# Attention kernel: the key groups' weights made on VectorE, and the heads copied ahead of the exponential

**Trace summary.** The page is one execution under the profiler, slowest core; times in us unless marked ns, Lnnn a source line. Parts: engine busy times, 40 slices in busy tenths (PEclk is TensorE's granted clock), DMA queues, the critical chain, the costliest instruction groups (busy, mean ns, idle before and its releaser), DMA issues.

```text
span 2150.7 us, 34945 instructions
## 1 busy us (share of the span) xinstructions
PE 2015.6 (94%) x11815; PEld 1283.7 (60%) x11903; DVE 1804.1 (84%) x3204; ACT 1599.2 (74%) x3122; POOL 586.7 (27%) x1704
## 2 busy tenths in 40 slices
PE   4888999999999999999999999999999999999976
PEld 1555566665666666665666666666566666666642
DVE  4887898898898888898888888989888888888834
ACT  3887787778777778878677887777777877788620
POOL 0011132332223332332222322232222233323332
PEclk9999999999999999999999999999999999999987
DMA  2798887776788777886677888886668887778800
GB/s 68 143 173 159 153 157 155 145 138 123 138 156 150 146 147 152 150 154 133 123 138 150 157 152 154 152 150 135 123 128 152 152 147 142 147 148 146 156 23 15
DMA packets 1083173, 297.47 MB, mean 138 GB/s; under 512 B 1068156, under 2 KB 1070684, under 8 KB 1082996
## 3 DMA queue, kind: packets, MB, share of 16 engines
q1 hardware_dynamic: 1081268, 294.78, 73.1%
q10 hardware_dynamic: 1728, 0.46, 0.1%
HBM read 18.35 MB, written 8.39 MB: 12 GB/s over the span
## 4 chain that ended last, share of the span: by engine, by line
PE 47%; DVE 21%; ACT 17%; issue 10%; POOL 5%; DMA 1%; ACTq 0%; DVEq 0%; POOLq 0%
PE psS L978 14%; DVE probs L724 9%; PE ps L1083 7%; ACT probs L463 7%; PE psO L996 5%; PE psO L997 5%; PE psO L998 5%; ACT split L474 4%; DVE split L734 4%; PE ps L1034 3%; PE ps L1024 2%; PE ps L1079 2%; ACT y L501 2%; POOL rsm L308 1%; DVE zg L832 1%
## 5 line engine op out<-in xcount | busy, mean ns | idle before, releaser
L463 ACT ACTIVATE probs<-psS,nb,sc 128x1024 f32<-128x1024 f32 x512 | 614.0, 1199 | 251.0 <-DVE probs L724 250.5
L734 DVE SCALAR_TENSOR_TENSOR split<-probs,weight,split 128x1024 f16<-128x1024 f32 x512 | 675.2, 1319 | 92.2 <-ACT split L474 86.3
L724 DVE TENSOR_SCALAR_CACHE_REDUCE probs<-psS,nsc 128x1024 bf16<-128x1024 f32 x512 | 655.1, 1280 | 101.3 <-PE psS L978 94.2
L474 ACT ACTIVATE split<-probs,weight 128x1024 f16<-128x1024 f32 x512 | 586.1, 1145 | 88.5 <-POOL weight L339 87.4
L996 PE MATMUL psO<-turned_p,vh 128*128 128x256 f16 x2048 | 559.5, 273 | 23.7 <-ACT zg L481 23.7
L997 PE MATMUL psO<-turned_p,vh 128*128 128x256 f16 x2048 | 559.2, 273 | 0.0
L998 PE MATMUL psO<-turned_p,vl 128*128 128x256 f16 x2048 | 559.0, 273 | 0.0
L978 PE MATMUL psS<-kh,qh 128*128 128x512 f16 x1024 | 305.7, 380 | 10.9 <-ACT probs L463 7.4
L978 PE MATMUL psS<-kh,ql 128*128 128x512 f16 x1024 | 305.5, 380 | 0.0
L978 PE MATMUL psS<-kl,qh 128*128 128x512 f16 x1024 | 305.5, 380 | 0.0
L1083 PE MATMUL ps<-zg,ew_s 128*128 128x512 f32 x512 | 268.1, 606 | 11.7 <-DVE zg L832 9.3
(11 more groups left out here) (175 smaller groups left out, 2333.0 us busy)
## 6 DMA issues: line engine op xcount, KB each, us to landing
h<-x_in SPq DMA_DIRECT2D x32, 256.0 KB, 3.8
turned_p<-split SPq DMA_TRANSPOSE x512, 4.3
tt<-x_in SPq DMA_DIRECT2D x32, 256.0 KB, 3.8
out<-ob SPq DMA_DIRECT2D x32, 256.0 KB, 3.0
ew_s<-expert_w SPq DMA_DIRECT2D x1, 512.0 KB
wkv_s<-l_wkvT SPq DMA_DIRECT2D x1, 128.0 KB
bkv_s<-l_bkv_rows SPq DMA_DIRECT2D x1, 128.0 KB
turned_p<-c_sel SPq DMA_DIRECT2D x1, 96.0 KB
```

What stands on the lines that cost most here:

```text
L463: nc.scalar.activation(probs[:, k % RP, :], bank("scores", k), ACT.Exp, scale=sc[:, :], bias=nb[:, t % 2, g:g + 1], accum_out=rowsum[:, t ...
L474: nc.scalar.activation(split[:, k % RH, 0, :], probs[:, k % RP, :], ACT.Copy, scale=weight[:, t % 2, g:g + 1]).then_inc(high_split, 1)
L724: v.tensor_scalar(probs[:, k % RP, 0:KG // 2].bitcast(bf16), bank("scores", k), nsc[:, :], None, ALU.mult, ALU.min, accum_out=nb[:, t % 2, ...
L734: v.scalar_tensor_tensor(split[:, k % RH, 1, :], probs[:, k % RP, :], weight[:, t % 2, g:g + 1], split[:, k % RH, 0, :], ALU.mult, ALU.sub ...
```

**Timings so far.**

| what | before |
|---|---|
| median of 3 runs | 2152.53 us (2152.06 to 2152.56) |
| profiled execution: its time / its span | 2152.65 us / 2150.7 us |
| TensorE matmul busy | 2015.6 us (94%) |
| VectorE busy | 1804.1 us (84%) |
| ScalarE busy | 1599.2 us (74%) |
| GpSimd busy | 586.7 us (27%) |
| chain that ended last | PE 47%; DVE 21%; ACT 17%; issue 10%; POOL 5% |

**Task.**

```python
q = jnp.einsum('bhwc,cd->bhwd', h, Wq) + bq      # h: group-normalised x
k = jnp.einsum('bhwc,cd->bhwd', h, Wk) + bk
v = jnp.einsum('bhwc,cd->bhwd', h, Wv) + bv
scores = jnp.einsum('bnc,bmc->bnm', qf, kf) * C ** (-0.5)
attn = jax.nn.softmax(scores, axis=-1)           # over 4096 keys
o = jnp.einsum('bnm,bmc->bnc', attn, vf)
o = jnp.einsum('bnc,cd->bnd', o, Wo) + bo
x = x + o
...
# layer 1, per token: layer norm, linear windowed attention (residual),
# layer norm, router, softmax, the best 2 of 8 experts (residual)
```

**Change tried.** The weights of the four key groups were made by GpSimd, in the slot behind the join of the sums, ahead of that slot's other work. They are now made by VectorE, directly behind the reciprocal that they need. In ScalarE's order of a slot, the copy of `psO` moves from behind the exponential to the place between the split and the exponential.

```diff
# GpSimd
-            def part_weights(t):
-                p = t % 2
-                pool.wait_ge(inverse_made, t + 1)
-                nc.gpsimd.tensor_scalar(weight[:, p, :], rescale[:, p, :], inverse[:, p:p + 1], PTOP, ALU.mult,
-                                        ALU.mult).then_inc(weights_made, 1)
...
             for slot in range(END):
-                if slot - 1 in TOTAL_AT:
-                    part_weights(TOTAL_AT[slot - 1])
                 if slot in TOTAL_AT:
                     join_sums(TOTAL_AT[slot])
# ScalarE
             for slot in range(END):
                 if slot - DELAY in SCORE_AT:
                     split_high(*SCORE_AT[slot - DELAY])
+                if slot in HEADS_AT:
+                    copy_heads(HEADS_AT[slot])
                 if slot in SCORE_AT:
...
                     store_centred(CENTRE_AT[slot])
-                if slot in HEADS_AT:
-                    copy_heads(HEADS_AT[slot])
# VectorE
                 dve.wait_ge(total_made, 3 * t + 3)
                 p = t % 2
                 v.reciprocal(inverse[:, p:p + 1], total[:, p:p + 1]).then_inc(inverse_made, 1)
+                dve.wait_ge(inverse_made, t + 1)
+                v.tensor_scalar(weight[:, p, :], rescale[:, p, :], inverse[:, p:p + 1], PTOP, ALU.mult,
+                                ALU.mult).then_inc(weights_made, 1)
```

**After the run.** Run time stayed within half a per cent, down by 0.31%.

The kernel after the change takes 2145.80 us (median of 8 runs) against 2152.55 us before (8 runs): 6.75 us less, a ratio of 0.9969 with a 95% interval of 0.9958 to 0.9980. The forecast was 2130 us. The profiled execution has a span of 2142.2 us.

What follows compares the result with a forecast made beforehand. TensorE, busy for 94% of the span, was taken as the bound. 2152.5 - 22 (copy) + 2 (VectorE's operations) - 2 (hop to GpSimd) gave about 2130 us, 8 times in 10 between 2119 and 2146.

Steps and rivals of the forecast that it cites:

- TensorE's idle time as the only thing that counts: Premise for the whole kernel: TensorE, busy 94% of the span, bounds it; a term counts only by TensorE idle time removed or added.
- The copy's term: Once per query tile, ScalarE empties psO some 1.3 us earlier, removing TensorE's wait of 0.85 us each: 20 to 24 us gained.
- VectorE's 128 operations: Making the weights on VectorE adds 128 x 0.22 = 28 us of its time; 2 us charged, as 16% of its span is free.
- The hop to GpSimd: The weights no longer pass to GpSimd and wait in its queue; 2 us credited, since little of ScalarE's 87.4 us wait reaches TensorE.
- The strongest way to the other side: Where VectorE runs back to back, its 28 us fall fully on the path: near 2160 us; slower was given 0.07.
- a later bank of scores: Within the 2160 us case: the copy's wait moves to the next bank of scores, which the later exponential frees late.

**Why the prediction was wrong.**

22 us were forecast and 6.75 us came. The main cause is that the two halves of the change work against each other. In 26 of the 32 tiles one of the weights' operations, now on VectorE, coincides with GpSimd's addition of the residual and stands for 1.09 us in the mean instead of 0.23 us. The next operation of VectorE, which makes an expert's input, is late by as much, and TensorE, which had just been freed from its wait for the copy, waits for that input instead: 28.9 us in all, against 13.3 us with the copy moved alone. With nothing changed but the addition held back until the weights were made, this wait was 6.0 us and the kernel took 2127.74 us, 18.1 us less than the full change.

That the time fell at all, as forecast, is in part luck. A steady tile, from its first maximum to the next tile's, takes as long as before (61.19 and 61.21 us, both in the second image): there the collision took back all that the early copy gave. What is left of the gain lies, in the profiled executions, almost all in tiles 2 and 3, and belongs to the term that was credited with 2 us, together with a clock that the prediction did not consider.

- **TensorE's idle time as the only thing that counts.** This premise failed too, on a smaller scale. In the profiled executions it fell by only 1.2 us (135.1 to 133.9), while the span fell by 8.5 us; the other 7.3 us are TensorE's busy time, on the same matmuls. Before the change its granted clock fell from 1.00 to 0.50, the lower level of 1.2 GHz, in tiles 2 and 3, within waits of 3.80 and 3.79 us; after the change it stayed at 1.00 there.
- **The copy's term (20 to 24 us).** The mechanism was right and the size somewhat too high. The wait for the copy fell from 23.7 to 1.3 us, and the copy's move alone gained 17.2 us (2151.33 to 2134.15). In a steady tile it is worth 0.76 us (61.19 to 60.43), as much as the wait there (0.70 us); in tiles 2 and 3 it gained nothing (57.41 to 57.26 and 58.58 to 58.70 us).
- **VectorE's 128 operations (28 us of its time, 2 us charged).** This is the step that failed. It priced each at 0.22 us, from small operations that met nothing, and charged by VectorE's free share of the span. 102 cost that; 26 cost 1.09 us in the mean, 0.86 us more than the median, or 22 us together, in just the slot where TensorE had lost its slack. The kernel paid 18.1 us for the collision, where the sum had 2. A free share of 16% says nothing of a slot in which the next operation is waited for. The prediction did not ask what the removed GpSimd step had kept apart: with the weights on GpSimd the addition could only begin behind them; without them it begins as its load lands.
- **The hop to GpSimd (2 us credited).** Mis-sized, in the first tiles. There the weights stood behind GpSimd's chain of small operations for the layer norm; ScalarE waited 2.71 us for them in tile 2, was late with the layer norm's output, and in TensorE's wait for that the clock fell. Tiles 2 and 3 became 3.75 and 4.05 us shorter, of which 1.56 and 1.55 us are the shorter wait; the rest goes with the clock, which no run moved alone. With the weights alone moved, TensorE's wait was as short (2.25 us), but the clock fell for half as long as before instead of not at all, and the two tiles gained only 1.8 and 2.0 us; with the copy alone nothing. In the steady tiles nothing is left of this term, with the collision (61.21 us against 61.19 before) or without (60.39 against 60.43 for the copy alone).
- **The strongest way to the other side (2160 us).** It saw the danger on VectorE but told it as the ordinary price of 28 us in full plus a later bank of scores. The bank cost little: TensorE's wait for the exponential ahead of the scores went from 7.4 to 10.3 us in all. What took the gain back was one operation in a tile, not all four.
- **Two halves.** Copy alone 17.2 us, weights alone 2.8 us, sum 20.0; together 6.75 us; together without the collision 23.6 us. The prediction added the terms; the 13 us missing from the sum are what the one half does to the other, and holding the addition back gave 18.1 us.

The Trainium skill, "SBUF — State Buffer", section "SBUF: two separate sides", says that VectorE and GpSimd share one pair of SBUF ports, that an operation holds it to its end, and that the other engine then blocks fully, where VectorE's operation runs in a two-port mode or reads two SBUF inputs against a GpSimd operation that reads SBUF. The trace agrees: the weights' operation ended 0.03 us after the addition did, and the addition that began under the split's low part, which reads two SBUF inputs, took 1.95 us and not 1.28. Which of the two conditions the weights' operation meets, with one SBUF tensor and a scalar per partition as its inputs, no run here separates.

In the last image the change made a tile longer (60.73 to 61.24 us), and the weights on VectorE cost 0.47 us even without the collision (59.96 for the copy alone, 60.43 with both and the residual held back); which wait that is stays open.

**What to carry to other kernels.**

When an operation is moved from one engine to another, look at what its old place kept in order: the work behind it in the old queue starts earlier, and may now run at the same time as the moved operation and contend with it. Price a moved operation in the slot in which it will stand, beside what the neighbouring engine does in that microsecond, not by the mean of its kind or by a free share of the span. And where two small edits are made together, time each alone: here the smaller half hid three fifths of the larger one's gain. Look at the granted clock beside the waits, too: two waits of 3.8 us cost more than their length here, because TensorE came out of them at half its clock.

**What the runs showed of the hardware.**

A tiny operation can stand until a large one of the neighbouring engine ends: VectorE's tensor_scalar on 4 elements in a partition, 0.23 us by itself, took 1.06 us and up to 1.32 us, and the profile counts that standing as VectorE's busy time, not as a wait, so no view of waits names it. It shows only in the spread of the line's durations (229/232/1321 ns), and most of the rise of VectorE's busy time (55.0 us) is this line: 52.4 us, of which 128 x 0.23 would be 29.4.

It works both ways, and the trace of before had it already. GpSimd's timeline there, two steps of the layer norm's chain, the second under VectorE's split (its low part ran from 645.79 for 1.28 us):

```profile
645.65 0.20 POOL L306 TENSOR_TENSOR rsm<-rsm 128x4 f32<-128x4 f32 x1
645.92 1.21 POOL L308 TENSOR_TENSOR rsm<-rsm,halves 128x4 f32<-128x4 f32 x1
```

A step of 0.20 us took 1.21 us and ended as the split ended. This row would have warned of the collision.

TensorE's clock can fall within one wait of some microseconds. In the kernel before TensorE idled for 3.80 us up to 153.16; its granted clock is 1.00 up to 151.50 and 0.50 from 151.60 to 158.30. At that level two matmuls of the scores took 1.06 us instead of 0.59, and one of the value product 0.42 instead of 0.27.
